# Reordering the last stage of a four-layer recurrent stack: RNN steps between products, gelu ahead of steps, gate chain ahead of x1

**Profile.** How to read it: one execution, slowest core, us unless ns; L and a number is a source line. 1 busy time by engine, 2 the same in 40 slices (tenths; PEclk the granted TensorE clock), 3 DMA queues, 4 the chain that set the end, 5 groups by cost and what they waited for, 6 DMA issues and landing times.

```text
span 317.6 us, 7485 instructions
## 1 busy us (share of the span) xinstructions
PE 310.9 (98%) x2312; PEld 286.5 (90%) x2312; DVE 216.1 (68%) x954; ACT 161.4 (51%) x680; POOL 25.7 (8%) x43
## 2 busy tenths in 40 slices
PE   8999999999999999999999999999999999998986
PEld 4798988999999999999999999999999999997973
DVE  3357677777777777777777777777777777776520
ACT  4444345555556465555546564655555464453321
POOL 4000000000010100001010101000010101000111
PEclk9999999999999999999999999999999999999999
DMA  7700020202021020303030110303030201102101
GB/s 239 319 3 18 4 83 2 84 3 85 3 67 38 19 84 3 100 0 101 0 86 15 46 55 6 96 2 99 0 101 0 82 19 35 52 5 83 52 18 35
DMA packets 17299, 17.00 MB, mean 54 GB/s; under 512 B 4064, under 2 KB 16256, under 8 KB 17280
## 3 DMA queue, kind: packets, MB, share of 16 engines
q1 hardware_dynamic: 17088, 16.64, 16.9%
q10 hardware_dynamic: 192, 0.12, 0.2%
HBM read 14.40 MB, written 2.36 MB: 53 GB/s over the span
## 4 chain that ended last, share of the span: by engine, by line
PE 94%; DMA 2%; DVE 2%; SPq 1%; ACT 1%; issue 0%; POOL 0%; DVEq 0%; POOLq 0%
PE ps_z L675 9%; PE ps_a L522 9%; PE ps_n L583 8%; PE ps_rh L680 7%; PE ps_rh L673 7%; PE ps_b L366 6%; PE ps_c L366 5%; PE ps_a L465 5%; PE ps_a L527 5%; PE ps_a L484 4%; PE ps_n L333 3%; PE ps_rh L366 3%; PE ps_n L587 3%; PE ps_b L373 3%; PE ps_c L373 2%; PE ps_c L496 2%
## 5 line engine op out<-in xcount | busy, mean ns | idle before, releaser
L904 ACT ACTIVATE rgate<-ps_rh 128x32 f32<-128x32 f32 x128 | 25.2, 197 | 68.6 <-PE ps_rh L673 68.5
L910 ACT ACTIVATE cand<-ps_rh 128x32 f32<-128x32 f32 x128 | 25.2, 197 | 50.1 <-PE ps_rh L680 50.1
L1212 DVE SCALAR_TENSOR_TENSOR rh<-rgate,hist 128x32 f32<-128x32 f32 x128 | 24.7, 193 | 37.1 <-ACT rgate L904 34.8
L675 PE MATMUL ps_z<-hist,u_scaled 128*128 128x32 f32 x256 | 49.6, 276 | 0.0
L583 PE MATMUL ps_n<-rnn,ada 128*128 128x32 f32 x256 | 47.5, 268 | 0.6 <-ACT rnn L897 0.6
L673 PEld LDWEIGHTS ps_rh<-hist,u_scaled 128*128 128x128 f32 x256 | 42.7, 189 | 4.7 <-DVE hist L1225 1.1
L680 PEld LDWEIGHTS ps_rh<-rh,u_scaled 128*128 128x128 f32 x256 | 38.3, 188 | 6.7 <-DVE rh L1212 5.6
L583 PEld LDWEIGHTS ps_n<-rnn,ada 128*128 128x128 f32 x256 | 40.3, 191 | 4.4 <-ACT rnn L897 3.3
L680 PE MATMUL ps_rh<-rh,u_scaled 128*128 128x32 f32 x256 | 43.9, 254 | 0.0
L1221 DVE SCALAR_TENSOR_TENSOR take<-zgate,cand 128x32 f32<-128x32 f32 x128 | 24.2, 189 | 27.5 <-ACT cand L910 27.5
L673 PE MATMUL ps_rh<-hist,u_scaled 128*128 128x32 f32 x256 | 41.4, 244 | 0.0
(11 more groups left out here) (172 smaller groups left out, 644.9 us busy)
## 6 DMA issues: line engine op xcount, KB each, us to landing
gates_wide<-gate_rows_scratch SPq DMA_DIRECT2D x62, 128.0 KB, 3.0
xin<-x_t_dram SPq DMA_DIRECT2D x16, 128.0 KB, 2.4
w<-w_pack_dram SPq DMA_DIRECT2D x4, 512.0 KB, 7.4
out_dram<-yout SPq DMA_DIRECT2D x15, 128.0 KB, 2.5
moe<-moe_pack_dram SPq DMA_DIRECT2D x1, 908.0 KB, 10.3
gru<-gru_pack_dram SPq DMA_DIRECT2D x1, 384.0 KB, 3.8
ada<-ada_pack_dram SPq DMA_DIRECT2D x1, 337.5 KB, 3.9
gru<-gru_pack_dram SPq DMA_DIRECT2D x1, 262.0 KB, 2.7
```

What stands on the lines that cost most here:

```text
L675: mm(ps_z[p][:, cols(s)], gate_u(1), before, start=False, stop=True, skip_group_check=True).then_inc(z_mm, 1)
L904: fn(rgate[:, :], ps_rh[p][:, cols(s)], ACT.Tanh, scale=0.5).then_inc(r_ready, 1)
L910: fn(cand[:, :], ps_rh[p][:, CB + s * B:CB + (s + 1) * B], ACT.Tanh).then_inc(cand_ready, 1)
L1212: v.scalar_tensor_tensor(rh[:, :], rgate[:, :], 1.0, before, ALU.add, ALU.mult).then_inc(rh_ready, 1)
```

**Old kernel.**

- time, median of 3 runs: 320.42 us (319.32 to 324.62)
- time of the profiled execution: 319.6 us
- its span: 317.6 us
- TensorE busy: 310.9 us (98%)
- VectorE busy: 216.1 us (68%)
- ScalarE busy: 161.4 us (51%)
- granted TensorE clock: 1.0 in all slices
- chain that ended last: TensorE 94%, DMA 2%, VectorE 2%, ScalarE 1%

**Reference program.**

```python
x = x + gru(cond, x)        # per step: z, r = sigmoid(xW + hU + v); h = (1-z)*h + z*tanh(xW + (r*h)U + v)
x = x + moe(x, cond)        # shared SwiGLU-like expert + top-2 of 8 routed experts (gelu), divided by 3
x = x + adapter(x, cond)    # mid = gelu(x@down + (x@a2)@b2); out = mid@up + (mid@b1)@a1; a, b per sequence
x = x + rnn(x, cond)        # per step: h = tanh(x@Wx + b + h@Wh)
```

**Patch.** On TensorE, RNN steps of chunks 13 and 14 and some products of the epilogue change places. On ScalarE, the gelu of the last chunk's second hidden half stands ahead of step 4 and of the gelu of the adapter's middle, and the gelu of each group of the last adapter stands ahead of later RNN steps. On VectorE, the router's gate chain of the last chunk goes partly between the two halves of `gate_hidden` and wholly ahead of `make_x1`. No instruction is added or taken away.

```diff
--- before.py
+++ after.py
@@ -705,40 +705,40 @@
             pe.wait_ge(x0_lo_ready, c)
             up_low(UP_BANKS[0], 0, 4)
             up_low(UP_BANKS[0], 1, 5).then_inc(rw1_mm, 1)
+            pe.wait_ge(n_prefilled, LAST)
+            step(LAST - 2, 1)
             pe.wait_ge(logit_ready, c)
             up_high(ps_c, 0, 0)
-            pe.wait_ge(hid_ready, 2 * c - 2)
-            moe_down(2)
-            moe_down(3).then_inc(moe_mm, 1)
-            pe.wait_ge(n_prefilled, LAST)
-            step(LAST - 2, 1)
             up_high(ps_c, 1, 1)
             up_low(ps_c, 0, 0)
             up_low(ps_c, 1, 1).then_inc(sw1_mm, 1)
             step(LAST - 2, 2)
-            u_and_down(c)
-            step(LAST - 2, 3)
+            pe.wait_ge(hid_ready, 2 * c - 2)
+            moe_down(2)
+            moe_down(3).then_inc(moe_mm, 1)
             up_high(UP_BANKS[1], 0, 6)
             up_high(UP_BANKS[1], 1, 7)
-            add_low_rank(c, um_ready, 1, pre_mm)
+            step(LAST - 2, 3)
+            u_and_down(c)
             up_low(UP_BANKS[1], 0, 6)
             up_low(UP_BANKS[1], 1, 7).then_inc(rw1_mm, 1)
             step(LAST - 2, 4)
             pe.wait_ge(gelu_ready, 2 * c - 2)
             up_high(ps_b, 0, 2)
+            add_low_rank(c, um_ready, 1, pre_mm)
             up_high(ps_b, 1, 3)
-            v_and_up(c)
             up_low(ps_b, 0, 2)
             up_low(ps_b, 1, 3).then_inc(sw3_mm, 1)
             step(LAST - 2, 5)
+            v_and_up(c)
             pe.wait_ge(wide_ready, 1)
             gates_by_row()
+            step(LAST - 2, 6)
             add_low_rank(c, vm_ready, 0, ada_mm)
-            step(LAST - 2, 6)
+            step(LAST - 2, 7)
             pe.wait_ge(shared_ready, c)
             shared_down(0, LAST_MOE)
             shared_down(1, LAST_MOE)
-            step(LAST - 2, 7)
             for k in range(2):
                 pe.wait_ge(last_hid_ready, k + 1)
                 moe_down(2 + k, LAST_MOE)
@@ -751,7 +751,6 @@
             moe_down(1, LAST_MOE).then_inc(moe_mm, 1)
             pe.wait_ge(n_prefilled, NC)
             step(LAST - 1, 1)
-            step(LAST - 1, 2)
 
             def low_rank_group(g, part, src, ready, done):
                 pe.wait_ge(ready, g + 1)
@@ -770,18 +769,19 @@
             low_rank_group(0, A2, x1, x1_group, u_mm_group)
             low_rank_group(1, A2, x1, x1_group, u_mm_group)
             whole_group(0, DOWN_BANKS, A_DOWN, x1)
-            step(LAST - 1, 3)
+            step(LAST - 1, 2)
             add_group(0, DOWN_BANKS, 1, um_group, pre_group)
             whole_group(1, DOWN_BANKS, A_DOWN, x1)
+            step(LAST - 1, 3)
             add_group(1, DOWN_BANKS, 1, um_group, pre_group)
             step(LAST - 1, 4)
-            step(LAST - 1, 5)
             low_rank_group(0, B1, mid, mid_group, v_mm_group)
             low_rank_group(1, B1, mid, mid_group, v_mm_group)
             whole_group(0, ADD_BANKS, A_UP, mid)
-            step(LAST - 1, 6)
+            step(LAST - 1, 5)
             add_group(0, ADD_BANKS, 0, vm_group, ada_group)
             whole_group(1, ADD_BANKS, A_UP, mid)
+            step(LAST - 1, 6)
             add_group(1, ADD_BANKS, 0, vm_group, ada_group)
             step(LAST - 1, 7)
 
@@ -942,24 +942,24 @@
             step(LAST - 2, 1)
             tanh_w1(c)
             step(LAST - 2, 2)
-            step(LAST - 2, 3)
             act.wait_ge(gates_ready, c)
             widen().then_inc(wide_ready, 1)
+            step(LAST - 2, 3)
+            gelu_hidden(c, 1)
+            step(LAST - 2, 4)
             gelu_mid(c)
-            step(LAST - 2, 4)
-            gelu_hidden(c, 1)
-            step(LAST - 2, 5)
-            step(LAST - 2, 6)
-            step(LAST - 2, 7)
+            for k in range(5, 8):
+                step(LAST - 2, k)
             step(LAST - 1, 0)
             act.wait_ge(n_ready, LAST * ST - ST)
             prefill_rnn(1)
-            for k in range(1, 6):
+            step(LAST - 1, 1)
+            step(LAST - 1, 2)
+            gelu_mid_group(0)
+            step(LAST - 1, 3)
+            gelu_mid_group(1)
+            for k in range(4, 8):
                 step(LAST - 1, k)
-            gelu_mid_group(0)
-            gelu_mid_group(1)
-            step(LAST - 1, 6)
-            step(LAST - 1, 7)
 
             for k in range(ST):
                 step(LAST, k)
@@ -1232,10 +1232,10 @@
             add_t_term(c)
             low_x0(c, 0)
             gate_hidden(c, 0)
+            gate_steps(c, range(0, 6))
             gate_hidden(c, 1)
-            gate_steps(c, range(0, 8))
+            gate_steps(c, range(6, GATE_STEPS))
             make_x1(slice(0, CB), 0, ps_a, moe_mm, c - 1, x1_ready)
-            gate_steps(c, range(8, GATE_STEPS))
             masked(c, u_mm, um_ready)
             silu_w1(c)
             masked(c, v_product_mm, vm_ready)
```

**Estimate beforehand.** TensorE, 98% busy, bounds the kernel; only its gaps and the loads exposed behind them can be won. Removable 0.84 + 1.7 = 2.5 us, 0.7 back, net 1.8: 318.6 us, in 317.0 to 320.4.

**Effect.** The edit hardly moved the run time (-0.35%).

The kernel after took 318.5 us (median of 22 runs, 318.12 to 322.72), the kernel before 320.07 us in the runs beside it. The ratio is 0.9965, 95% interval 0.9949 to 0.9981: about 1.1 us faster (0.6 to 1.6). The two medians lie 1.6 us apart, at the upper end of that interval.

The account below looks back on a forecast made before the run.

Parts of the forecast that it names:

- five waits of TensorE: Epilogue: idle for the gated hidden half (0.61 us) and x1 (0.23 us), two tanh (0.55 us each), gelu behind tanh (0.6 us).
- first part, waits removed: Ahead of moe_down(2) and u_and_down: idle times of 0.61 and 0.23 us go, about 0.84 us.
- first part, new waits: Step 2 of chunk 13 comes while ScalarE is still in gelu of the hidden half: about 0.4 us back.
- first part, net: MoE and chunk 13: 0.84 us removed less 0.4 us of new waits, 0.44 us.
- chunk 14, waits removed: Tail: step 2's tanh wait 0.55 us, the pair of steps 4 and 5 0.55, gelu behind tanh 5 0.6; 1.7 us.
- chunk 14, new waits: Tail: direct wait for the first x1 group 0.2 us, plus steps 4 and 7 behind one short product; 0.3 us.
- chunk 14, net: Tail: 1.7 us removed less 0.3 us of new waits, 1.4 us.
- step 2 of chunk 13: RNN step on TensorE, now coming while ScalarE is still in gelu of the hidden half: about 0.4 us of new wait.
- x1 of the first group: Chunk 14: the first x1 group is now waited for directly, a new wait of 0.2 us.
- Steps 4 and 7 of chunk 14: One product of 0.22 us ahead, about as long as tanh (0.20 us) and signals; an exposed load may cost 0.27 us.
- VectorE's part: Epilogue: the gate chain runs in VectorE's wait; no gain of its own was given.
- The way to the other side: ScalarE's order makes five or six moved steps late, 0.5 us each; about 321 us; no chance of its own given.

**Why the prediction was right, and where its sum was off.**

**The main cause.** The kernel became faster, 318.5 against 320.07 us (ratio 0.9965, 0.9949 to 0.9981), because TensorE, which is busy 98% of the span and works its list in order, met fewer unready inputs in the epilogue; its work is the same. With the new order of the first part alone (the MoE and chunk 13) the stretch from the last router product to step 1 of chunk 14 fell from 15.20 to 14.32 us, and the stretch from there to the input product of chunk 15 stayed (6.28 and 6.29 us). With the new order of chunk 14 alone the second stretch fell to 5.67 us and the first gained nothing. The two add up to what the whole change shows in the traces, 0.88 + 0.60 = 1.48 us.

**The bound and the places: right.** The prediction named five waits of TensorE to go: for the second gated hidden half (0.61 us idle), for x1 (0.23 us), for two tanh of neighbouring RNN steps, and for gelu behind a tanh. Four are gone from the trace after, and that for x1 is down to 0.10 us. The forecast of 318.6 us lies by the measured 318.5, but that closeness is partly luck: it takes 1.8 us from 320.42 us, the median of three runs, and in the runs beside the kernel after the kernel before took 320.07 us. Too large a gain was taken from too high a start.

**The sum: two errors that partly cancel.** The prediction expected a net gain of 1.8 us; the traces show 1.48 us, and the whole runs about 1.1 us (0.6 to 1.6). By its terms, where the traces are read from weight load to weight load, less what the same two loads are apart without a wait (the net rows are the gains of the two stretches, and agree but for rounding):

| term | forecast | traces |
|---|---|---|
| first part, waits removed | 0.84 | 1.30 |
| first part, new waits | 0.4 | about 0.4 |
| first part, net | 0.44 | 0.88 |
| chunk 14, waits removed | 1.7 | 1.65 |
| chunk 14, new waits | 0.3 | 1.07 |
| chunk 14, net | 1.4 | 0.60 |

**The removed waits of the first part were undersized.** The prediction counted TensorE's idle time alone, 0.61 + 0.23 us. It had said itself that the weight load exposed behind a gap can be won too, and counted that in chunk 14, but not here. Weight loads of the kernel before:

```profile
290.61 0.19 PEld L366 LDWEIGHTS ps_c<-x_hi,up_lo 128*128 128x128 f32 x1
291.61 0.73 PEld L522 LDWEIGHTS ps_a<-hid,moe 128*128 128x128 f32 x4 [0.82 <-DVE hid L1110]
...
293.17 0.30 PEld L583 LDWEIGHTS ps_n<-rnn,ada 128*128 128x128 f32 x2
293.81 0.52 PEld L465 LDWEIGHTS ps_a<-x,adapt 128*128 128x128 f32 x4 [0.34 <-DVE x L1147]
```

The load for the gated hidden half comes 1.00 us behind the one before it, where such an up product has a turn of 0.12 us, and the load for x1 0.64 us behind that of the step, whose turn is 0.22: 0.88 and 0.42 us are lost.

**The new waits of the first part had the right size, but mostly other places.** The prediction set 0.4 us for step 2 of chunk 13, whose tanh stands behind gelu of a hidden half on ScalarE. ScalarE's timeline of the kernel after:

```profile
291.29 0.60 ACT L846 ACTIVATE hid<-ps_rh 128x512 f32<-128x512 f32 x1 [0.89 <-PE ps_rh L373]
291.79 0.19 ACT L897 ACTIVATE rnn<-ps_n 128x32 f32<-128x32 f32 x1
```

The tanh starts 0.10 us before gelu ends and is through at 291.98 us. Meanwhile TensorE has the up products of 291.24 to 292.03 us to do, and loads step 2's weights at 292.03 us, 0.35 us behind the load of the product before it; before the change those two loads stood 0.25 us apart. The wait is 0.1 us. That neighbours on ScalarE overlap is stated in the Trainium skill, "ScalarE: Activation LUTs", section "What ACT_TABLE_LOAD costs" (about 93 ns); the trace agrees with 0.10 us.

The other 0.3 us stand where the prediction named nothing: 0.10 us ahead of the x1 products, 0.06 us ahead of the products of the adapter's middle (296.75 us), which wait for its gelu, and 0.13 us ahead of the low-rank sum at 298.41 us, which waits for VectorE's mask. Weight loads of the kernel after at the last of these:

```profile
298.06 0.30 PEld L583 LDWEIGHTS ps_n<-rnn,ada 128*128 128x128 f32 x2
298.41 0.52 PEld L484 LDWEIGHTS ps_a<-proj,adapt_t 128*128 128x128 f32 x4
```

**The new waits in chunk 14 were undersized**, 0.3 us (0.2 for x1, 0.1 for steps 4 and 7) against 1.07. This is the term that the prediction had most wrong:

- *x1 of the first group: 0.2 us forecast, 0.49 us measured.* Before, step 2's wait for its tanh and VectorE's work on x1 ran side by side, so taking the first away only uncovers the second. With step 2 alone put back the tail is 0.22 us longer (5.90 against 5.68 us), where the prediction counted 0.55 less 0.2 us.
- *Steps 4 and 7 of chunk 14: 0.1 us forecast, 0.51 us measured.* The prediction held a product of 0.22 us against a tanh of 0.20 us and called the wait covered. But from one step to the next pass its own product, the signal, the tanh and the signal back: 0.59 us between the starts of two steps with nothing between them (305.30 and 305.89 us before), 0.62 us with one product between (304.42 and 305.04 us after). In turns of 0.22 us, a step and one product fill 0.44 us and a step and two products 0.66. So steps 4 and 7, with one product ahead, lost 0.26 and 0.25 us, and those with two ahead 0.04 us at most.
- *A product more ahead of step 4 does not mend it.* With step 4 moved behind the first B1 product the tail fell by 0.06 us only, because the next product then waits for gelu of group 1.

**The turn of 0.22 us.** The prediction took 0.14 us for a ready RNN step. That is what the chain shows, but between the weight loads of two neighbouring products pass 0.22 us, whether 32 or 128 columns stream. The Trainium skill, "TensorE: Matmul & The Clock Gate", section "LDWEIGHTS (loading the stationary operand)", gives columns / 1.2 ns for a load; for the two loads of 128 columns that the trace shows for each product this makes 0.21 us (an estimate), and the spacing of the loads in the trace, 0.22 us, agrees. That the loads set the turn is read from this, not tested.

**VectorE's part.** The prediction gave VectorE's new order only the part of filling a wait. On its own in the kernel before it took away the wait for x1 and 0.4 us of time (ratio 0.9988, 0.9978 to 0.9997). With VectorE's old order put back alone in the kernel after, the first stretch grew by 0.32 us, by a way that the prediction missed: the gates come later, so the copy `widen` of the gates on ScalarE starts at 295.03 us, 2 us later than in the kernel after, and tanh 3 of chunk 13, which stands behind it since the change, is late with it. That 0.32 us rests on one execution.

**The way to the other side** (five or six steps each losing 0.5 us, 321 us) did not happen: the moved steps that waited lost 0.03 to 0.26 us each, and the wait for x1 that step 2 of chunk 14 had covered 0.49 us.

**What to carry to other kernels.**

Before a chained step is put between products, compare the whole round (product, signal, function, signal) with the turns of the products that stand between two steps: here about 0.6 us against 0.22 us a turn, so two products are needed and one is half a cover. A removed wait is worth only what it exceeds the next wait that ran beside it; look for what else the engine's next instruction needs, on every engine. Where a list is reordered, a copy or a cast that feeds a side branch (`widen`) can stand ahead of the main chain, and its own input then sets the time.

**What the runs showed of the hardware that was not expected.**

The gate rows are written to DRAM and read back over the partitions, and their landing differs from execution to execution. The first of the four transfers that read them back was issued 3.28 to 3.39 us before the router product in every trace, but the slowest landed 4.5 us after its issue in the kernel before, 4.7 with chunk 14 alone reordered, 4.8 with VectorE's order alone, 3.9 in the kernel after and 3.8 with VectorE's order put back there. Where the second half of `gate_hidden` waited for it, it started 3.24, 3.39, 3.52 and, with VectorE's order put back, 2.54 us after the router product. TensorE stood 0.61, 0.77 and 0.89 us idle behind it in the three traces that kept its old order.

The new order on TensorE reaches the dependent product 4.17 us after the router product, and in none of the five traces with it does an idle time stand there, the one whose slowest transfer took 4.5 us (the first part's order alone) included. So the gain of the first part, 0.88 us, is that over an execution with a late landing; the old order with an early one would lose less, but no trace shows it. That may be a reason why the whole runs gain about 1.1 us and the traces 1.48.
